# Channel attention, third residual and second router as one pipeline over eight units

**Profiler page.** The page is one execution under the profiler, slowest core; times in us unless marked ns, Lnnn a source line. Parts: engine busy times, 40 slices in busy tenths (PEclk is TensorE's granted clock), DMA queues, the critical chain, the costliest instruction groups (busy, mean ns, idle before and its releaser), DMA issues. The chain is left out here.

```text
span 1003.1 us, 16680 instructions
## 1 busy us (share of the span) xinstructions
PE 699.8 (70%) x5712; PEld 382.0 (38%) x5712; DVE 682.0 (68%) x1907; ACT 432.4 (43%) x657; POOL 356.5 (36%) x528
## 2 busy tenths in 40 slices
PE   5619899998999889998976534887237562168870
PEld 3414343444443433334314323555126451045540
DVE  6629799997999789998924677553048477866420
ACT  3610677774777667776773210232224331002320
POOL 6761322223222322222221003587652000065874
PEclk9955899997999999999989556899759686579986
DMA  4740111122011201121005551244240033013432
GB/s 119 175 105 22 34 44 44 45 69 66 24 44 59 73 27 45 44 91 45 13 12 153 169 176 33 48 88 73 27 91 1 0 95 105 0 41 60 89 50 24
DMA packets 65424, 63.28 MB, mean 63 GB/s; under 512 B 7994, under 2 KB 54084, under 8 KB 65348
## 3 DMA queue, kind: packets, MB, share of 16 engines
q1 hardware_dynamic: 54084, 53.89, 18.0%
q0 software_dynamic: 11264, 8.40, 6.2%
HBM read 35.40 MB, written 26.48 MB: 62 GB/s over the span
## 5 line engine op out<-in xcount | busy, mean ns | idle before, releaser
L847 DVE TENSOR_REDUCE blockmax<-ps 128x4 f32<-128x512 f32 x576 | 359.3, 682 | 58.0 <-PE ps L1353 32.8
L1187 ACT ACTIVATE probs<-ps 128x1024 f32<-128x1024 f32 (+3 forms) x384 | 291.9, 808 | 159.8 <-PE ps L1389 153.3
L1353 PE MATMUL ps<-ka,qa 48*128 48x256 bf16 (+3 forms) x960 | 202.9, 308 | 26.1 <-DMA ka<-k_dram 13.9
L556 POOL TENSOR_SCALAR_AFFINE_SELECT probs<-probs 128x512 f32<-128x512 f32 x128 | 81.0, 634 | 276.7 <-ACT probs L1187 272.5
L1405 PE MATMUL ps<-probs,vaug 128*32 128x512 f32 (+3 forms) x1536 | 168.6, 511 | 12.2 <-ACT probs L1187 5.8
L1389 PE MATMUL ps<-qa,ka 51*128 51x512 bf16 (+3 forms) x768 | 151.3, 337 | 1.8 <-ACT probs L1187 1.4
L723 POOL DMA_INDIRECT probs<-xn_dram,idx x64 | 62.0, 968 | 202.9 <-DVE idx L1031 115.1
L1353 PEld LDWEIGHTS ps<-ka,qa 48*128 48x128 bf16 x960 | 82.2, 97 | 47.5 <-DVE blockmax L847 31.3
L1357 PE MATMUL ps<-halves_cut,halves_id 64*128 64x128 bf16 x512 | 99.4, 227 | 0.0
L1389 PEld LDWEIGHTS ps<-qa,ka 51*128 51x128 bf16 x768 | 47.1, 94 | 135.5 <-ACT probs L1187 108.1
L1359 PE MATMUL ps<-halves_cut,halves_id 64*128 64x64 bf16 x512 | 88.2, 195 | 0.0
(11 more groups left out here) (247 smaller groups left out, 1033.4 us busy)
## 6 DMA issues: line engine op xcount, KB each, us to landing
o_dram<-osum SPq DMA_DIRECT2D x16, 256.0 KB, 2.0
xn_dram<-probs SPq DMA_DIRECT2D x16, 256.0 KB, 2.5
q_dram<-split SPq DMA_DIRECT2D x32, 96.0 KB, 1.8
k_dram<-split SPq DMA_DIRECT2D x32, 96.0 KB, 1.9
qa<-q_dram SPq DMA_DIRECT2D x32, 96.0 KB
ka<-k_dram SPq DMA_DIRECT2D x32, 96.0 KB
V<-wp_dram SPq DMA_DIRECT2D x8, 384.0 KB, 3.1
AO<-wp_dram SPq DMA_DIRECT2D x8, 384.0 KB
```

The lines of the kernel that those rows point to most:

```text
L556: return gp.affine_select(out=out, in_=out, pattern=pattern, base=base, channel_multiplier=mult, compare_op=op, fill=fill)
L847: dve.tensor_reduce(blockmax[c][:, maxima_at(c, n):maxima_at(c, n) + 4], bank.rearrange("p (k c) -> p k c", k=4), AX.X, ALU.max).then_inc( ...
L1187: act.activation(probs[t % NP][:, 2 * pr:2 * pr + 2, off:512], ps[:, 2 * pr:2 * pr + 2, off:512], ACT.Exp, scale=SCALE).then_inc(exp_ok, 1)
L1353: ins = pe.matmul(bank[:, at * P:(at + k) * P], qa[par][mine, jp, qb * P:(qb + 1) * P], ka[par][mine, jp, kb * P:(kb + k) * P], start=True ...
```

**Timings so far.**

| | before |
|---|---|
| time, median of three runs | 1010.73 us (1009.41 to 1010.83) |
| profiled execution, its own time | 1004.86 us |
| span of the profiled execution | 1003.1 us |
| mean granted TensorE clock | 0.851 |
| busy: PE, DVE, ACT, POOL | 699.8, 682.0, 432.4, 356.5 us |

**Computes.**

```
x = x + attn_a(layernorm(x)); x = x + ffn(layernorm(x))       # B, S, D = 4, 1024, 128
# channel attention of q = layernorm(x), 16 heads of hd = 8 channels
wn = w / (EPS + sqrt(sum(w^2, 1) / fan_in)) * gain / sqrt(fan_in)     # for w_q, w_k, w_v, w_o
q, k, v = (q @ wn.T).reshape(B, S, 16, 8).transpose(0, 2, 1, 3)
q = q / (EPS + sqrt(mean(q^2, 3)));  k = k / (EPS + sqrt(mean(k^2, 3)))
attn = softmax(einsum('bnsh,bnsk->bnhk', q, k / sqrt(S)), 3)  # 8 x 8 channels per head
o = einsum('bnhk,bnsk->bnsh', attn, v) @ w_o
x = x + (query + o) * 0.5 / sqrt(0.5)                        # query = layernorm(x)
# ffn router: e = 8 experts take the best 512 tokens each
scores = (layernorm(x).reshape(4096, 128) @ Wg.T).T
```

**Change tried.** Removed lines that stand in the listing above are left out below. The two loops, the softmax between them and the router behind them become one sequence of slots, written out. In slot s unit s is projected and its keys scaled, while earlier units are in later steps; the softmax is done for each batch, and the new variances for each batch. Queries are copied unscaled by ScalarE, and the keys are multiplied by the reciprocal of the product of both norms. X is loaded by units. GpSimd normalizes units 0 to 5 for the router (LATE is 6), VectorE units 6 and 7. The turned unit is kept once, in `xt_all`, and read from there by both products.

```diff
+    B_LN, LATE, SLOTS = 4, 6, 7 + 2 * B
...
-                    store_xn(f, range(2 * B))
-                    store_x(1, range(B))
+                    for b in range(B):
+                        store_xn(f, (2 * b, 2 * b + 1))
+                        store_x(1, (b,))
...
+            for u in range(2 * B):
+                gp.wait_ge(ln_ok, B_LN + (1 if u == 0 else 2 if u < 4 else 3))
+                reached(gp, bt_ps, u - 1)
+                centre_and_scale(u % 2, 4 * u).then_inc(bx_ok, 1)
+            def of_unit(v, u):
+                return v[:, 4 * u:4 * u + 4].rearrange("p (n o) -> p n o", o=1).broadcast_to([P, 4, D])
+            for u in range(LATE):
+                gp.wait_ge(ln_ok, B_LN + 4 + u // 2)
+                link(gp.tensor_tensor(xn_of[u], X[:, 4 * u:4 * u + 4, :], of_unit(mean, u), ALU.subtract))
+                gp.tensor_tensor(xn_of[u], xn_of[u], of_unit(rstd, u), ALU.mult).then_inc(fs[1].x_ok, 1)
...
-                if l == 1:
-                    variances(6, 6 * B)
-                    dve.wait_ge(ln_ok, 7)
-                    normalize(1, range(2 * B))
...
+            def stats_of_unit(u):
+                dve.wait_ge(x2_in[u], 16)
+                token_stats(4 * u, 4)
+            def sums(u):
+                dve.wait_ge(sq_ok, u + 1)
+                dve.tensor_reduce(ss[u % 2][:], sq[u % 2][:].rearrange("p (n d) -> p n d", d=DH), AX.X, ALU.add).then_inc(ss_ok, 1)
+            def scaled_keys(u):
+                h = u % 2
+                dve.wait_ge(sds_ok, u + 1)
+                link(dve.tensor_scalar(knorm[:], sd[h][:, :, 1, :], EPS_MP, None, ALU.add))
+                link(dve.scalar_tensor_tensor(qknorm[:], sd[h][:, :, 0, :], EPS_MP, knorm[:], ALU.add, ALU.mult))
+                link(dve.reciprocal(qkrec[:], qknorm[:]))
+                keys = ps[:, 2 + 2 * h:4 + 2 * h, :].rearrange("p a (m s k d) -> p (a m) s k d", m=2, s=2, d=DH)[:, :, 1]
+                dve.tensor_tensor(qkn[h][:, :, 1, :].rearrange("p n (k d) -> p n k d", d=DH), keys,
+                                  qkrec[:].rearrange("p n (k o) -> p n k o", o=1).broadcast_to([P, 4, H, DH]),
+                                  ALU.mult).then_inc(qkn_ok, 1)
+            def row_maximum(b):
+                dve.wait_ge(cs_ps, 2 * b + 2)
+                link(dve.tensor_tensor(cm[:, b, :], ps[:, 6, b * P:(b + 1) * P], blockmask[:], ALU.add))
+                link(dve.tensor_reduce(cn[:, b:b + 1], cm[:, b, :], AX.X, ALU.max, negate=True))
+                dve.tensor_scalar(cb[:, b:b + 1], cn[:, b:b + 1], S ** -0.5, None, ALU.mult).then_inc(cm_ok, 1)
+            def shares(b):
+                dve.wait_ge(ce_ok, b + 1)
+                link(dve.reciprocal(cr[:, b:b + 1], cs[:, b:b + 1]))
+                dve.tensor_scalar(ca[:, b, :], ce[:, b, :], cr[:, b:b + 1], None, ALU.mult).then_inc(ca_ok, 1)
+            def mixer(b):
+                dve.wait_ge(c_ps, b + 1)
+                dve.scalar_tensor_tensor(cp[:, b, :], ident[:], 0.5 ** 0.5, ps[:, 1, 0:P], ALU.mult, ALU.add).then_inc(cp_ok, 1)
+            def add_mixed(u):
+                dve.wait_ge(bo_ps, u + 1)
+                xs = X[:, 4 * u:4 * u + 4, :].rearrange("p n c -> p (n c)")
+                dve.tensor_tensor(xs, xs, ps[:, 1, :], ALU.add).then_inc(b_ok, 1)
+                dve.wait_ge(b_ok, u + 1)
+                token_stats(4 * u, 4)
+            def new_variances(b):
+                variances(B_LN + 3 + b, STATS + 10 + 2 * b, KB * b, KB * b + KB)
+            STATS = 3 * B
+            stats_of_unit(0)
+            variances(B_LN, STATS + 1, 0, 4)
+            for u in range(1, 4):
+                stats_of_unit(u)
+            variances(B_LN + 1, STATS + 4, 4, 16)
+            for s in range(SLOTS):
+                tail = s > 2 * B
+                if s % 2 == 1 and 3 <= s and not tail:
+                    shares((s - 3) // 2)
+                if s % 2 == 0 and 4 <= s <= 2 * B + 2:
+                    mixer((s - 4) // 2)
+                if 4 <= s < 4 + 2 * B:
+                    add_mixed(s - 4)
+                if s == 2 * B + 1:
+                    shares(B - 1)
+                if s % 2 == 1 and 5 <= s < 5 + 2 * B:
+                    new_variances((s - 5) // 2)
+                if LATE + 5 <= s < 5 + 2 * B:
+                    if s == LATE + 5:
+                        reached(dve, fs[1].x_ok, fs[1].x_ok_0 + LATE)
+                    if s % 2 == 1:
+                        dve.wait_ge(ln_ok, B_LN + 4 + (s - 5) // 2)
+                    normalize(1, (s - 5,))
+                if s < 2 * B:
+                    sums(s)
+                    if s < 2:
+                        stats_of_unit(4 + 2 * s)
+                        stats_of_unit(5 + 2 * s)
+                    scaled_keys(s)
+                    if s == 1:
+                        variances(B_LN + 2, STATS + 8, 16, NB)
+                if s % 2 == 0 and 2 <= s <= 2 * B:
+                    row_maximum((s - 2) // 2)
...
+            def keep_turned(u):
+                act.wait_ge(bt_ps, u + 1)
+                act.activation(xt_all[:, u, :], ps[:, 0, :], ACT.Copy).then_inc(bt_sb, 1)
+            def queries_and_squares(u):
+                h = u % 2
+                act.wait_ge(bqk_ps, u + 1)
+                reached(act, cs_ps, u - 1)
+                act.activation(qkn[h][:, :, 0, :],
+                               ps[:, 2 + 2 * h:4 + 2 * h, :].rearrange("p a (m s c) -> p (a m) s c", m=2, s=2)[:, :, 0], ACT.Copy)
                 act.activation(sq[h][:].rearrange("p (a n) -> p a n", a=2), ps[:, 2 + 2 * h:4 + 2 * h, :], ACT.Square).then_inc(sq_ok, 1)
...
+            def norms(u):
+                act.wait_ge(ss_ok, u + 1)
+                act.activation(sd[u % 2][:].rearrange("p n s k -> p (n s k)"), ss[u % 2][:], ACT.Sqrt, scale=1.0 / DH).then_inc(sds_ok, 1)
+            def exponentials(b):
+                act.wait_ge(cm_ok, b + 1)
+                act.activation(ce[:, b, :], cm[:, b, :], ACT.Exp, bias=cb[:, b:b + 1], scale=S ** -0.5,
+                               accum_out=cs[:, b:b + 1]).then_inc(ce_ok, 1)
+            def through_output(b):
+                act.wait_ge(m1_ps, b + 1)
+                act.activation(m1[:, b, :], ps[:, 1, 0:P], ACT.Copy, scale=0.5 ** 0.5).then_inc(m1_ok, 1)
+            deviations(B_LN, 0, 4)
+            keep_turned(0)
+            deviations(B_LN + 1, 4, 16)
+            for s in range(SLOTS):
+                if s + 1 < 2 * B:
+                    keep_turned(s + 1)
+                if s % 2 == 1 and 5 <= s < 5 + 2 * B:
+                    b = (s - 5) // 2
+                    deviations(B_LN + 3 + b, KB * b, KB * b + KB)
+                if s < 2 * B:
+                    queries_and_squares(s)
+                    if s % 2 == 1 and s >= 3:
+                        through_output((s - 3) // 2)
+                    norms(s)
+                    if s == 1:
+                        deviations(B_LN + 2, 16, NB)
+                if s == 2 * B + 1:
+                    through_output(B - 1)
+                if 6 <= s < 6 + 2 * B:
+                    turned(1, (s - 6,))
+                if s % 2 == 0 and 2 <= s <= 2 * B:
+                    exponentials((s - 2) // 2)
...
+            def turn_first(u):
+                pe.wait_ge(bx_ok, u + 1)
+                for n in range(4):
+                    ins = pe.transpose(ps[:, 0, n * P:(n + 1) * P], xn[u % 2][:, n, :], ident[:])
+                ins.then_inc(bt_ps, 1)
+            def queries_and_keys(u):
+                h = u % 2
                 pe.wait_ge(bt_sb, u + 1)
                 reached(pe, qkn_ok, u - 1)
                 for n in range(4):
...
+                    ins = pe.matmul(ps[:, 2 + 2 * h + n // 2, (n % 2) * 2 * P:(n % 2 + 1) * 2 * P], xt_all[:, u, n * P:(n + 1) * P],
                                     wbT[:, 0:2, :].rearrange("p k n -> p (k n)"), start=True, stop=True)
                 ins.then_inc(bqk_ps, 1)
...
+            def channel_scores(u):
+                b, h = u // 2, u % 2
+                pe.wait_ge(qkn_ok, u + 1)
+                if h == 0:
+                    reached(pe, cm_ok, b)
                 for n in range(4):
...
+                    ins = pe.matmul(ps[:, 6, b * P:(b + 1) * P], qkn[h][:, n, 0, :], qkn[h][:, n, 1, :],
                                     start=(h == 0 and n == 0), stop=(h == 1 and n == 3))
...
+                ins.then_inc(cs_ps, 1)
+            def through_output(b):
+                pe.wait_ge(ca_ok, b + 1)
+                reached(pe, b_ok, 2 * b)
+                pe.matmul(ps[:, 1, 0:P], ca[:, b, :], wbT[:, 2, :], start=True, stop=True).then_inc(m1_ps, 1)
+            def from_values(b):
+                pe.wait_ge(m1_ok, b + 1)
+                pe.matmul(ps[:, 1, 0:P], wn[:, 2, :], m1[:, b, :], start=True, stop=True).then_inc(c_ps, 1)
+            def mixed(u):
+                pe.wait_ge(cp_ok, u // 2 + 1)
+                reached(pe, b_ok, u)
+                for n in range(4):
```

(123 more changed lines are left out.)

28 lines of the change are left out of this document (1 added, 27 removed).

**Estimate beforehand.** VectorE and its ScalarE round trips were taken to bound the loop, cross-engine chains the rest. Slot terms of 13, 23, 32, 14 and 5 us gave a stage of 87 against 94.6 us; kernel 1002.5 us, range 994 to 1010.

**Outcome.** Change in run time: +0.92%.

The changed kernel is slower. Over 20 executions of each it takes 1017.3 us (median) against 1009.5 us before; the ratio is 1.0092, with a 95% interval of 1.0065 to 1.0119; by the ratio that is about 9 us more, by the medians 7.8 us, where 8 us less had been forecast. The ratios and intervals here are over undisturbed executions alone, and are not the quotients of the medians.

What follows compares the result with a forecast made beforehand.

Steps and rivals of the forecast that it cites:

- What bounds the stage: Stage from first statistics to score copy, 94.6 us: loop bound by VectorE and its ScalarE round trips, rest by cross-engine chains.
- the normalizations handed to GpSimd: Normalization for the router: six of eight go to GpSimd, taking 6 of VectorE's 8.3 us.
- the new small operations: Added small dependent VectorE operations and split variances in the stage; named as a cost, without a size.
- Four full slots at 8 us each, 32 us: Middle of the stage: four slots that also carry addition, statistics, softmax and half a variance, 8 us each, 32 us.
- the engines' fixed orders lock together: Slower side: full slots wait for table load and squares behind an exponential; eight at 10 us, stage 104, kernel 1020; slower 0.12.
- The last normalization and router, 5 us: End of the stage, after the additions finish: last normalization and router take 5 us.
- 13 us until the first norms, as before: Start of the stage: 13 us until the first norms, unchanged from the kernel before.
- The first four slots: After the first norms: four slots of 3.5 us with 9 us of statistics and row maximum between them, 23 us.
- the additions that finish behind the loop: After the full slots: four slots that finish the additions, 14 us.
- Scaling only keys saves 0.9 us a unit, 7 us in all: Loop: scaling only keys halves the 1224 ns product and the reciprocals, 0.9 us a unit, 7 us in all.
- Table loads: ScalarE: about nine table loads of 1.28 us where there were three, part of them hidden behind waits.

**Why the prediction was wrong, and what made the kernel slower.**

**The cause.** In the pipeline each engine still executes one fixed list. TensorE's list had the mixing of unit s - 4 ahead of the projection of unit s. At each new batch the mixing needs a matrix that VectorE makes only behind the scaled keys of unit s - 1, so the projection of unit s, which was ready, waited behind it, and ScalarE's squares and VectorE's next sum behind the projection. Two slots of the loop took 11.7 and 11.6 us where a unit had taken 4 to 5 us before. With those two steps of TensorE's list exchanged and nothing else, the slots took 6.9 and 7.5 us, and the kernel went from 1.0092 to 1.0028 of the time before (interval 0.9995 to 1.0061): about 6.5 of the 9 us, give or take 4. This is shown by the run. (A slot is counted here from VectorE's sum of the squares of one unit to that of the next; the two are slots 4 and 6, the first of each new batch.)

**What bounds the stage** was read rightly in part. The forecast had the loop as VectorE with its round trips, and so it was, and the parts behind it were chains across engines: overlap shortened them by 18.8 us (from 50.4 to 31.5 us between the sum of squares of the last unit and the score copy). What wasn't drawn from it: in the loop before, VectorE was busy 29.8 of 37.0 us (first line: kernel before, second: slots 4 to 7 after; columns: stretch, length, busy time of PE, PEld, DVE, ACT and POOL, granted clock, DMA share, GB/s).

```profile
748.00:785.00 37.00, 24.20 (x140) 19.97 (x140) 29.77 (x32) 18.01 (x29) 10.53 (x11) 0.96 0.00 0
```

```profile
778.00:820.30 42.30, 28.25 (x124) 24.39 (x124) 24.93 (x70) 16.09 (x28) 8.23 (x8) 0.69 0.12 34
```

Work of the same engine laid under such a loop is moved, not hidden, beyond what fits into its few us of waits: additions, statistics, softmax steps and variances are VectorE's too. In the changed kernel VectorE has only 4 us less to do in the whole stage (60.5 against 64.5 us), though the cheaper scaling alone took 5.6 us off it and the normalizations handed to GpSimd another 6.2: the new small operations, which the forecast named but gave no price, took some 8 us back. And it waits more: 48 us of 108 against 30 of 94.6.

**"Four full slots at 8 us each, 32 us"** is the step that failed. They took 42.2 us (from the scaled keys of unit 3 to those of unit 7; 42.0 from sum to sum). With projection and mixing exchanged they took 33.0 us from sum to sum, so the count of the work was nearly right and the path was not. The estimate counted what VectorE has to do in a slot, with the waits inside the scaling, but not the path VectorE - TensorE - ScalarE - VectorE that the written orders close once per batch. The forecast had named this as the way to the slower side, "the engines' fixed orders lock together", with 10 us a slot; the measured slots are 10.5 us on average, and the likelihood given to it (slower: 0.12) was too low. It hung on a table load and on squares behind an exponential, though, and the lock was another one: the projection behind the mixing. Its total of 104 us doesn't follow from its terms either: four slots at 10 instead of 8 us make 95 us, not 104, so that it came near the measured 108 us was in part luck.

**"The last normalization and router, 5 us"** was less than half of what it took, the second step that failed: 11.5 us from the end of the last addition's statistics to the score copy. The last units are turned, copied and routed one behind the other through one PSUM bank, and the granted clock was 0.62 over the stretch: the router products of a unit took 2.07 us. In two of the experiments, with projection and mixing exchanged and with the exponential left out, the code there is the same and the clock was 1.00. They took 1.13 us, and the stretch 8.3 us, so the chain itself is 3.3 us longer than forecast and the clock adds as much. From the start of the last addition it is 9.9 us instead of 13.1 (the products of the last unit, first in the changed kernel, then with projection and mixing exchanged):

```profile
844.01 2.07 PE L1497 MATMUL ps<-xnT,wgw 128*128 128x256 f32 x4 [0.69 <-ACT xnT L1234]
...
847.26 0.42 DVE L933 COPY sc<-ps 128x256 f32<-128x256 f32 x1 [7.76 <-PE ps L1486]
```

```profile
831.10 1.13 PE L1497 MATMUL ps<-xnT,wgw 128*128 128x256 f32 x4 [0.69 <-ACT xnT L1234]
...
832.89 0.42 DVE L933 COPY sc<-ps 128x256 f32<-128x256 f32 x1 [4.48 <-PE ps L1486]
```

These 3.3 us aren't due to the order. They aren't a clear loss of the changed kernel either, since it had the higher clock (0.84 against 0.74) in the stretch ahead, from the last sum of squares to the last addition, and took 18.4 us there against 20.1: the two together differ by 1.6 us.

**"13 us until the first norms, as before"**: 15.3 us. The first projection stands behind the turn of the second unit, which now needs a second set of variances. No run tested this. The first four slots, forecast at 23 us, took 23.6 us, and the additions that finish behind the loop 15.5 us instead of 14. The terms add up to 108 us against the forecast 87, and of the 21 us between them 10 are the full slots and 6.5 the last normalization and router.

**"Scaling only keys saves 0.9 us a unit, 7 us in all"**: VectorE's product fell from 1224 to 691 ns and its reciprocal from 953 to 553 ns, as the forecast had it, but the time didn't follow. With this part alone in the kernel before, the ratio was 0.9994 (0.9956 to 1.0033), and two units of the loop took 9.4 to 10.7 us instead of 8.6 to 9.3. ScalarE has the copy of the queries (0.6 us) ahead of the squares, the squares come later, and TensorE, idle longer, projects at the lower clock in every second unit (3.06 us against 1.89). The copy and the clock weren't tried apart. In the kernel before the term was worth 0 within some 4 us either way, not 7 us.

**Table loads** rose from three to nine, as forecast, eight of them in the stage, and cost nothing that shows in the time. With the exponentials left out, so that no load was left in the stage, the kernel took 1.0113 of the time before (1.0058 to 1.0168), and the steps to the sums of units 5 and 7, with two loads each, stayed at 9.3 us. Six of the eight loads lie whole in ScalarE's waits for VectorE. The Trainium skill, in "ScalarE: Activation LUTs", section "What ACT_TABLE_LOAD costs", gives 1283 ns for a load and a further drain of about 1380 ns for a switch. The trace agrees on the load (1283 ns). It shows no such drain: a load that starts at 773.86 us ends at 775.14 us, the square root starts at 775.15 us, and the VectorE step behind it at 775.49 us.

**GpSimd.** That its work would slow VectorE wasn't in the forecast. It does, in single steps, its new work as well as the normalization that was there before: the product of the norms, on 64 columns, takes 224 ns alone and up to 1114 ns beside a GpSimd operation of 1040 ns. The Trainium skill, in "SBUF — State Buffer", section "SBUF: two separate sides", says that the pair of ports these two engines share is locked for a whole instruction, also by a VectorE operation with two inputs in SBUF. That is what this step has, and the trace agrees. With GpSimd's new operations cut to a quarter the stage was 1.4 us shorter and the time no better (1.0104).

**The clock.** In the two long slots the granted clock was 0.57 and 0.59, and behind its waits of 2.83 and 2.97 us TensorE worked at the lower of its two levels (1.2 of 2.4 GHz): the mixing took 2.1 us instead of 1.06 and the projection up to 3.62 instead of 1.89. In the loop before the clock was 0.96 (748 to 785 us). With products of zeros put into TensorE's waits slot 4 ran at the full clock and still took 9.5 us; with projection and mixing exchanged it also ran at the full clock and took 6.9 us. So, by these profiles, of the 4.8 us of this slot 2.2 are the clock and 2.6 the order by itself, and exchanging the two steps brings both. The products of zeros gained no time in all (1.0094): they put off the mixing of slot 6 by 0.9 us, and with them the last stretch took 13.4 us even at the full clock.

**What stays open.** With the projection first, and with ScalarE's squares ahead of the new variances as well (ratio 1.0031, 1.0001 to 1.0062), the kernel isn't faster than before. Some 3 us of the loss seem to be left, but the intervals (0.9995 to 1.0061 with the first alone) hardly tell this from none. Where the rest lies isn't shown. In the profiles the start is 2 us longer, the steps to the sums of units 2 and 3 are 3.0 and 2.5 us longer, and the odd slots have VectorE's softmax, addition and variances in a row ahead of the next sum. How much each is worth in time wasn't tried, and neither was making the mixer ahead of the keys on VectorE, the other way out of the same lock.

**What to carry to other kernels.**

Before merging stages into one pipeline, look at the busy share of the engine that bounds the loop: what is laid under it must be other engines' work, or it only moves. Then, for each engine's list, ask of every step that can wait what stands behind it: a step that is ready, and that the bounding engine needs next, must stand ahead of one that waits for that same engine. And a saving on one engine counts only if the round of the others, with what was handed to them, is shorter than the new one.

**What the runs showed of the hardware.**

- The granted clock of one stretch differed between kernels with the same code in it: from the last addition to the score copy 1.00 in two of the kernels and 0.67 in another, and the stretch took 9.9 or 13.1 us. Router products for one unit took 1.13 or 2.07 us.
- Eight table loads of 1283 ns (10.3 us in sum) in a stage of 108 us cost nothing that shows in the time (1.0113 without them, 1.0092 with them), since six of them ended while ScalarE still had to wait; one of the others put off a VectorE step by 0.2 us.
- A VectorE operation on 64 columns with two inputs in SBUF took 224 ns alone, and 1.1 us beside a GpSimd operation of 1040 ns.
